# Attention in a token tower: a running key-value state between blocks of 128 tokens, and 19 chunks of the shared network ahead of the expert tiles

## The diff under test

The scores are computed only for the four diagonal blocks (four 64 x 128 products). What earlier blocks give to later ones goes through a state of 64 x 193: TensorE transposes k of the first three blocks (`kt_psum`), ScalarE copies the result, TensorE multiplies each with its v (`attn4`), and VectorE adds the three gains up, starting with the class token's state (`add_states`). The output of a block is then one product of q with its state and one of its masked scores with v. `attn4` stands in the middle of chunk 4 of the projection, and behind `down(2)` in the shared network. VectorE's adds stand ahead of the features of chunk 6. Besides, 19 instead of 18 chunks of the shared network stand ahead of the tiles, the sample's third `finish` moves from behind the tiles to behind the first tile's split, `combine(0)` stands one chunk earlier, and the PSUM banks of the tiles are renamed to suit.

```diff
@@
-NQB = 18
+NQB = 19
@@
-XT, GU, HT, YB = (5, 6), (1, 0), 7, 2
+XT, GU, HT, YB = (5, 6), (0, 2), 7, 1
@@
-        at = r[:, 0:4, :]
+        at = r[:, 0:4, 0:P]
+        k_rows = r[:, 0, P:P + (NT - 1) * M].rearrange("p (j m) -> p j m", m=M)
+        states = r[0:M, 1:NT, P:P + D + 1]
@@
-            return ((A2, 0), (A1, 0), (A0, 0), (A0, 2 * P))[j]
+            return ps[:, A2, j * P:(j + 1) * P]
+
+        def gain_place(j):
+
+            return ps[0:M, (A1, A1, A0)[j], (j % 2) * (D + 1):(j % 2 + 1) * (D + 1)]
+
+        def state_at(i):
+            return state[:, :] if i == 0 else states[:, i - 1, :]
@@ ScalarE (take_k_rows is called where attn3 was)
-            def attn3(a):
-
-                act.wait_ge(at_diag, a + 1)
-                for j in range(NT - 1):
-                    bank, c0 = score_place(j)
-                    ins = act.activation(at[:, j, P:T - P * j], ps[:, bank, c0 + P:c0 + T - P * j], ACT.Copy)
-                ins.then_inc(at_rest, 1)
+            def take_k_rows(a):
+
+                act.wait_ge(kt_psum, a)
+                act.activation(k_rows.rearrange("p j m -> p (j m)"), ps[:, A0, 0:(NT - 1) * M], ACT.Copy).then_inc(kt_ready, 1)
@@ VectorE
                 for j in range(nt):
-                    bank, c0 = score_place(j)
-                    ins = dve.tensor_tensor(at[0:TP, j, 0:TP], ps[0:TP, bank, c0:c0 + TP], causal[0:TP, 0:TP],
+                    ins = dve.tensor_tensor(at[0:TP, j, 0:TP], score_place(j)[0:TP, 0:TP], causal[0:TP, 0:TP],
                                             ALU.mult)
...
+            def add_states(a):
+
+                dve.wait_ge(state_psum, a + 1)
+                for j in range(NT - 1):
+                    ins = dve.tensor_tensor(state_at(j + 1), gain_place(j), state_at(j), ALU.add)
+                    if j < NT - 2:
+                        ins.then_inc(state_step, 1)
+                        dve.wait_ge(state_step, (NT - 2) * (a - 1) + j + 1)
+                ins.then_inc(state_ready, 1)
@@ VectorE's order
                 attn3(b)
                 if b >= 2:
                     places(b - 1, [1])
+                add_states(b)
                 remainders(b, 6)
                 attn5(b)
                 remainders(b, 7)
@@
                     places(B - 1, [0])
                 if q == Q_SCORES:
                     attn3(B)
+                    add_states(B)
                     places(B - 1, [1])
                     places(B - 1, [2])
                 if q == Q_RK:
@@
             for i in range(NTILE + 3):
                 if i < NTILE:
                     tile_low(i)
+                if i == 0:
+                    finish(2)
                 if 1 <= i < NTILE + 1:
                     tile_hidden(i - 1)
                 if i >= 3:
                     tile_out(i - 3)
 
-            finish(2)
             hidden(NQB)
             for n in range(3):
                 cls_hidden(n)
@@
             cls_hidden_t()
             hidden(NQB + 2)
             cls_shared()
+            combine(0)
             hidden(NQB + 3)
-            combine(0)
-            hidden(NQB + 4)
             combine(1)
             combine(2)
-            hidden(NQB + 5)
+            hidden(NQB + 4)
             combine(3)
             cls_combine()
             for t in range(NT):
@@ TensorE
-            def project(a, k):
+            def project(a, k, recs=range(6)):
...
-                for i in range(6):
+                for i in recs:
...
-                ins.then_inc(tok_group, 1)
+                if 5 in recs:
+                    ins.then_inc(tok_group, 1)
@@
                 if a == B:
                     pe.wait_ge(rk_ready, B - 1)
+                if a >= 1:
+                    for j in range(nt - 1):
+                        ins = pe.transpose(ps[:, A0, j * M:(j + 1) * M], r[M:P, R_QK, j * P:(j + 1) * P], ident[M:P, M:P])
+                    ins.then_inc(kt_psum, 1)
                 for j in range(nt):
-                    bank, c0 = score_place(j)
-                    ins = pe.matmul(ps[0:TP, bank, c0:c0 + W - P * j], r[0:M, R_K, j * P:j * P + TP],
-                                    r[0:M, R_QK, j * P:W], start=True, stop=True)
+                    c = slice(j * P, j * P + TP)
+                    ins = pe.matmul(score_place(j)[0:TP, 0:TP], r[0:M, R_K, c], r[0:M, R_QK, c], start=True, stop=True)
                 ins.then_inc(at_psum, 1)
+
+            def attn4(a):
+                pe.wait_ge(kt_ready, a)
+                for j in range(NT - 1):
+                    ins = pe.matmul(gain_place(j), k_rows[:, j, :], v[:, j, :], start=True, stop=True)
+                ins.then_inc(state_psum, 1)
 
             def attn5(a):
                 W, TP, nt = width(a)
@@
                               stop=True).then_inc(state_psum, 1)
                 pe.wait_ge(at_diag, a + 1)
                 if a >= 1:
-                    pe.wait_ge(at_rest, a)
-                    pe.wait_ge(state_ready, 1)
+                    pe.wait_ge(state_ready, a + 1)
+
                 def place(i):
                     return ps[0:TP, AV_BANK[i // 2], (i % 2) * (D + 1):(i % 2 + 1) * (D + 1)]
 
                 if a >= 1:
                     for i in range(nt):
-                        pe.matmul(place(i), r[0:M, R_QK, i * P:(i + 1) * P], state[:, :], start=(i % 2 == 0),
+                        pe.matmul(place(i), r[0:M, R_QK, i * P:(i + 1) * P], state_at(i), start=(i % 2 == 0),
                                   stop=False, skip_group_check=True)
                 for i in range(nt):
-                    for j in range(i + 1):
-                        ins = pe.matmul(place(i), at[0:TP, j, (i - j) * P:(i - j) * P + TP], v[0:TP, j, :],
-                                        start=(nt == 1), stop=(j == i), skip_group_check=True)
+                    ins = pe.matmul(place(i), at[0:TP, i, 0:TP], v[0:TP, i, :], start=(nt == 1), stop=True,
+                                    skip_group_check=True)
                 ins.then_inc(av_psum, 1)
@@ TensorE's order
                 attn3(b)
-                project(b, 4)
+                project(b, 4, range(3))
+                attn4(b)
+                project(b, 4, range(3, 6))
                 attn5(b)
                 project(b, 5)
@@
                 if q >= 2:
                     down(q - 2)
+                if q == Q_SCORES:
+                    attn4(B)
```

More of the change, by code:

```diff
@@ L197, in build @@
             e_ready ee_ready odds_ready oddsc_ready s_ready scan_ready c_ready p_ready phi_ready
-            qk_ready k_in at_psum at_diag at_rest state_psum state_ready av_psum den_ready rden_ready hh_ready hn_ready
+            qk_ready k_in at_psum at_diag kt_psum kt_ready state_psum state_step state_ready av_psum den_ready rden_ready hh_ready hn_ready
             xpose2 nta_ready ntb_ready wo_psum h2_ready xn2_ready xpose3 xh_ready xl_ready
@@ L211, in build @@
          e_ready, ee_ready, odds_ready, oddsc_ready, s_ready, scan_ready, c_ready, p_ready, phi_ready,
-         qk_ready, k_in, at_psum, at_diag, at_rest, state_psum, state_ready, av_psum, den_ready, rden_ready, hh_ready, hn_ready,
+         qk_ready, k_in, at_psum, at_diag, kt_psum, kt_ready, state_psum, state_step, state_ready, av_psum, den_ready, rden_ready, hh_ready, hn_ready,
          xpose2, nta_ready, ntb_ready, wo_psum, h2_ready, xn2_ready, xpose3, xh_ready, xl_ready,
@@ L669, in _ @@
                 sines(b, 5)
-                attn3(b)
+                take_k_rows(b)
                 sines(b, 6)
@@ L696, in _ @@
                 if q == Q_SCORES:
-                    attn3(B)
+                    take_k_rows(B)
                 if q == Q_X2:
```

## What the kernel has to compute

```python
q = (elu(x @ Wq) + 1) * scale          # (512, 64)
k = elu(x @ Wk) + 1
v = x @ Wv                             # (512, 192)
log_f_cum = clip(cumsum(log(sigmoid(x @ Wf + bf))), -20, 20)
cum_kv = cumsum(exp(-log_f_cum)[..., None] * (k[..., :, None] * v[..., None, :]), axis=1)
h = einsum('blm,blmd->bld', q, exp(log_f_cum)[..., None] * cum_kv) / denominator
...
shared = (silu(x @ ws_gate) * (x @ ws_up)) @ ws_down      # hidden width 768
h = h + alpha * shared + (1 - alpha) * routed
```

## Where the time went without the edit

| | before |
|---|---|
| time, median of 3 runs | 581.56 us (580.43 to 583.87) |
| profiled execution | 580.34 us |
| its span | 578.5 us |
| TensorE busy (PE) | 557.0 us, 96% |
| VectorE busy (DVE) | 363.1 us, 63% |
| ScalarE busy (ACT) | 245.8 us, 42% |
| GpSimd busy (POOL) | 172.3 us, 30% |
| share of TensorE in the chain that ended last | 85% |

### Its profile

How to read it: one execution, slowest core, us unless ns; L and a number is a source line. 1 busy time by engine, 2 the same in 40 slices (tenths; PEclk the granted TensorE clock), 3 DMA queues, 4 the chain that set the end, 5 groups by cost and what they waited for, 6 DMA issues and landing times.

```text
span 578.5 us, 9030 instructions
## 1 busy us (share of the span) xinstructions
PE 557.0 (96%) x3247; PEld 512.0 (88%) x3247; DVE 363.1 (63%) x1041; ACT 245.8 (42%) x342; POOL 172.3 (30%) x200
## 2 busy tenths in 40 slices
PE   2999999999999999999999999999999799999996
PEld 2998999798999989999979999977888699999775
DVE  5636787533768736779762796466877346666527
ACT  2455464755135653442565522253233135454310
POOL 5321332213215221674311460002201314444400
PEclk9998999999999999999999999999998999999999
DMA  8910048000000000210000010411100652431173
GB/s 296 331 37 19 1 155 289 29 0 28 13 25 20 19 0 10 74 55 1 1 0 10 20 46 10 141 78 38 47 1 19 197 183 82 133 95 55 50 219 109
DMA packets 23647, 42.48 MB, mean 73 GB/s; under 512 B 2662, under 2 KB 15204, under 8 KB 23508
## 3 DMA queue, kind: packets, MB, share of 16 engines
q1 hardware_dynamic: 19568, 33.31, 18.0%
q0 software_dynamic: 3472, 8.07, 3.9%
q10 hardware_dynamic: 564, 0.53, 0.4%
HBM read 31.73 MB, written 14.79 MB: 80 GB/s over the span
## 4 chain that ended last, share of the span: by engine, by line
PE 85%; DVE 6%; ACT 3%; DMA 3%; issue 2%; POOL 1%; ACTq 0%; DVEq 0%; POOLq 0%
PE ps L1308 46%; PE ps L1501 3%; PE ps L1387 2%; PE ps L1553 2%; PE ps L1555 2%; PE ps L1364 2%; PE ps L1463 1%; PE ps L1467 1%; PE ps L1465 1%; PE ps L1466 1%; PE ps L1464 1%; POOL slots L436 1%; PE ps L1531 1%; PE ps L1535 1%; PE ps L1532 1%
## 5 line engine op out<-in xcount | busy, mean ns | idle before, releaser
L1308 PE MATMUL ps<-w_tok,feat 128*128 128x192 f32 x1728 | 292.2, 330 | 11.6 <-ACT feat L472 10.3
L1308 PEld LDWEIGHTS ps<-w_tok,feat 128*128 128x128 f32 x1728 | 284.1, 192 | 15.0 <-issue 14.6
L406 POOL TENSOR_SCALAR feat<-x,f_col 128x512 int32<-128x512 f32 x108 | 91.5, 862 | 210.7 <-PE ps L1308 204.3
L477 ACT ACTIVATE feat<-feat 128x1536 f32<-128x1536 f32 x35 | 51.9, 1484 | 116.5 <-DVE feat L772 116.5
L768 DVE SCALAR_TENSOR_TENSOR feat<-x,f_col,feat 128x512 f32<-128x512 f32 x105 | 76.6, 783 | 1.4 <-POOL feat L406 0.9
L480 ACT ACTIVATE feat<-feat,half_pi 128x1536 f32<-128x1536 f32 x36 | 56.2, 1561 | 0.0
L442 POOL DMA_INDIRECT ydram<-yr,xs x39 | 37.4, 959 | 55.0 <-DVE yr L1082 55.0
L436 POOL DMA_INDIRECT slots<-pay_a,posi x17 | 18.4, 1083 | 74.2 <-DVE posi L1009 70.8
L1501 PE MATMUL ps<-w_down,hid_ring 128*128 128x192 f32 x192 | 37.6, 341 | 0.5 <-issue 0.4
L772 DVE TENSOR_SCALAR feat<-feat 128x1536 int32<-128x1536 int32 x35 | 37.2, 1062 | 1.2
L584 ACT ACTIVATE s_ring<-ps 128x512 f32<-128x512 f32 x24 | 14.4, 599 | 52.0 <-PE ps L1467 52.0
(11 more groups left out here) (276 smaller groups left out, 857.0 us busy)
## 6 DMA issues: line engine op xcount, KB each, us to landing
slots<-in_blank SPq DMA_DIRECT2D x1, 5031.0 KB, 19.5
x<-in_xT SPq DMA_DIRECT2D x16, 256.0 KB, 2.6
w_tok<-in_wT SPq DMA_DIRECT2D x7, 576.0 KB, 10.2
xs<-slots SPq DMA_DIRECT2D x5, 645.0 KB, 5.8
yin<-ydram SPq DMA_DIRECT2D x8, 384.0 KB, 6.6
raw_a<-in_wea SPq DMA_DIRECT2D x4, 384.0 KB, 5.6
raw_b<-in_web SPq DMA_DIRECT2D x4, 384.0 KB, 6.3
w_tok<-in_wT SPq DMA_DIRECT2D x4, 288.0 KB, 8.5
```

What stands on the lines that cost most here:

```text
L406: ins = pool.tensor_scalar(feat[:, k % SLOTS, i, :].bitcast(I32), x[:, x_block(k), :], f_col[:, fi:fi + 1], 1.0, ALU.mult, ALU.mult)
L477: act.activation(feat[:, k % SLOTS, 0:3, :], feat[:, k % SLOTS, 0:3, :], ACT.Sin, scale=TWO_PI).then_inc(sin_ready, 1)
L1308: ins = pe.matmul(ps[:, TOK[a % 2][t // 2], (t % 2) * D:(t % 2 + 1) * D], feat[:, k % SLOTS, i, t * P:(t + 1) * P], w_tok[:, k, i, :], sta ...
```

## A guess before measuring

TensorE, busy 96% of the span, was taken to set the pace. 581.6 us less 8.4 (attention) and 3.0 (moved chunk) plus 1.5 (`finish` and new waits) gave 571.7 us, 8 times in 10 between 568.5 and 576.5 us.

## Measured

The kernel now needs 0.77% more time.

The changed kernel takes 588.06 us (median of 20 runs) against 582.18 us for the kernel before (median of 20): a ratio of 1.0077, 95% interval 1.0057 to 1.0096. It is slower by about 0.8%, where 571.7 us was forecast. One of the 20 executions of the changed kernel took 1447.73 us and is left out of the ratio; nothing recorded shows what held it up.

What follows compares the result with a forecast made beforehand.

Steps and rivals of the forecast that it cites:

- the new waits: In the projection: waits for k's copy behind two sines and for the three adds, perhaps 1 us in all.
- the way to slower: Projection: late k copy and adds starve TensorE 4 us in each of four samples, about 586 us; chance of slower 0.02.
- The attention's saving: Attention 1 to 4: fewer products with v and score columns, less gains and transposes, net 2.1 us a sample, 8.4 us.
- the three gains: Attention: three gain products of 193 columns come in on TensorE, 1.0 us a sample.
- The 19th chunk: Shared network: a chunk moved ahead of the tiles starts them 0.6 us later, shortens the tail 3.6 us; gain 3.0 us.
- the third `finish`: Tiles: `down(18)` now waits for it, which may take back 0.5 us.
- The hole of 3.0 us: Ahead of the tiles: TensorE idles 3.0 us for the slots' load, and the moved chunk fills it.
- The adds: Projection: VectorE's three adds hold back chunk 6's features; priced with k's copy at perhaps 1 us in all.

## Review

### Why the prediction was wrong

The forecast was 571.7 us; the change took 588.06 us, 0.8% over the kernel before. The main cause is one wait: TensorE's gain products, in the middle of chunk 4 of the projection, stood still 4.5 us in each of two samples for ScalarE's copy of the transposed k, and the clock then stayed low for a while: 9.0 us of waiting and 4.4 us of slower matmuls, about 13.5 us in all. With that copy put ahead of chunk 5's sines in ScalarE's order, and nothing else moved, the kernel took 572.99 us, 1.8% under the kernel before, with no such wait.

- **The step that failed** is the one that priced the new waits, "for k's copy behind two sines in ScalarE's order and for the three adds, perhaps 1 us in all". They cost about 13.5 us. The same danger was named as the way to slower, at 4 us in each of four samples, and given a chance of 0.02; it came at 4.5 us in two samples, with the slower clock on top. It was sized by the wrong row: the sines that TensorE had waited for up to 1.1 us are those of chunk 4 in the first sample's projection, at 48.65 us, where there is no attention of 512 tokens, no ranks and no slot computation. That row says nothing of a result that stands behind chunk 5's sines in the later samples. What had to be read was ScalarE's timeline there: in the kernel before, the copies of the score blocks at the same place ended at 234.66 us and were wanted at 234.76 us, a margin of 0.1 us. The change wants ScalarE's result 5.2 us sooner, behind half a chunk and shorter scores, and the copy ends only 0.6 us sooner: a wait of 4.5 us.
- **Why the sines are late** was not looked at either. VectorE waits for the ranks, computes slots for 3.1 us and only then makes chunk 5's features. With that computation moved behind the masks the kernel took 572.36 us and the wait was gone as well. In sample 1 there are no ranks to wait for, and the gain products didn't wait.
- **The clock** was in no term of the sum. After each 4.5 us of rest the gain products took 2.19 us instead of 1.20 us, and the half chunk behind them up to 6.16 us instead of 4.17 us.
- **The attention's saving** was forecast at 2.1 us a sample, 8.4 us in all. In sample 1, where nothing waits, scores, chunk 4, gains and outputs took 13.34 us instead of 15.23 us (143.99 - 130.65 and 146.54 - 131.31 on the two timelines), 1.9 us. The sum was nearly right; the three gains hold TensorE for 1.1 us and not 1.0, and chunk 4 in two halves takes 0.2 us more than in one piece. From four times 1.9 us the 1.7 us have to be taken that TensorE waits in attention 4 for the normalized heads: VectorE begins them at 414.13 us though the products end near 412.3 us, because the slot computation and the experts' splits stand ahead of them. The attention's part alone, with the copy ahead, gained 5.8 us.
- **The 19th chunk** was forecast at 3.0 us, less 0.5 us for the third `finish`. Alone it gained 5.3 us (577.53 us), 3.3 us by the profiled spans. The hole of 3.0 us was filled and the third `finish` took back 0.5 us, both as foreseen. Not foreseen was the clock behind the hole: there the kernel before took 2.86 us for a down product of eight records that takes 1.46 us at full clock, 1.4 us that went too. What is left of the 5.3 us isn't accounted for.
- **The adds** on VectorE ahead of chunk 6's features, the other half of the feared way to slower, cost nothing that shows: with the copy put ahead and the adds where they were, TensorE waited for no sines behind 80 us.

With both parts and the copy ahead the kernel took 572.99 us, 1.3 us from the forecast. That closeness is in part luck: of the forecast's terms the attention's gain was too large (8.4 us, less 1 us for waits, where its part alone gave 5.8 us), the 19th chunk's too small (2.5 us net, where it gave 5.3 us), and the two errors nearly cancel.

### What to carry to other kernels

When a change moves the moment at which one engine's result is wanted, look up in the timeline when the instruction at that place of the producer's order ended in the kernel before, and how long that was before its use; a list of waits shows no margin, and here it was 0.1 us. Look up too where in the kernel a wait of such a list lies before it is used as a price: here it lay in another sample. Queues are in order, so a 0.3 us copy costs what stands ahead of it: the Trainium skill says the same, "PSUM — Partial Sum Buffer" (Engine vs sequencer instructions), of ScalarE's and VectorE's queues, and the copy that was ready to run at 223.9 us and ran at 232.86 us agrees. And count a pause of several microseconds on TensorE at more than its length, since the matmuls behind it can run slower: here 9.0 us of rest in two pauses cost another 4.4 us, half as much again.

### What the runs showed of the hardware

The granted clock also fell where TensorE was never idle. Changed kernel, around the router of sample 1, by stretches (us from start to end, length, busy us and records of TensorE, of its weight loads, of VectorE, ScalarE and GpSimd, granted clock, DMA share, GB/s):

```profile
187.50:190.70 3.20, 3.20 (x31) 3.18 (x29) 2.76 (x4) 1.06 (x1) 2.71 (x3) 1.00 0.00 0
190.70:195.40 4.70, 4.70 (x20) 4.70 (x20) 4.06 (x18) 4.65 (x6) 0.12 (x1) 0.64 0.02 3
```

Ahead of the fall TensorE ran eight transposes and then 20 matmuls of ten columns each, back to back; the 16 records behind them took 4.53 us, where 24 take 4.17 us at full clock, a loss of about 1.7 us. The kernel before showed no fall at this router but one at the last router (its down product at 433.92 us took 1.98 us instead of 1.46 us), and the run with the 19th chunk alone showed neither in its profile. So where the clock falls differs from profile to profile; what decides it wasn't tried. Nor does each fall cost its full length: from that down product to the third one behind it the kernel before took 12.8 us (433.92 to 446.76 us), and the run with the 19th chunk alone, at full clock, 12.5 us (434.30 to 446.78 us), since it waited 1.0 us for VectorE's second `finish` instead.
